# Attention on one core: the value products of two key tiles issued together at every second step, with four probability buffers

**Profiler page.** How to read it: one execution, slowest core, us unless ns; L and a number is a source line. 1 busy time by engine, 2 the same in 40 slices (tenths; PEclk the granted TensorE clock), 3 DMA queues, 4 the chain that set the end, 5 groups by cost and what they waited for, 6 DMA issues and landing times.

```text
span 445.0 us, 6566 instructions
## 1 busy us (share of the span) xinstructions
PE 401.5 (90%) x1971; PEld 184.4 (41%) x1971; DVE 330.9 (74%) x709; ACT 243.0 (55%) x432; POOL 89.8 (20%) x82
## 2 busy tenths in 40 slices
PE   8198998989985899999988999998999998989986
PEld 4045647474473523433522334542343542233334
DVE  4955897989746798676778877788887777888223
ACT  1014253431543116777665787666788657667742
POOL 2950313113035101043101125101024300000000
PEclk9789899999997999999998999999999999999999
DMA  8910000000056401036611026632024552000101
GB/s 244 380 66 2 0 25 0 24 1 1 1 177 178 145 24 50 2 119 192 193 46 28 1 74 184 195 100 74 1 71 135 179 162 73 1 1 1 49 0 47
DMA packets 25768, 36.08 MB, mean 81 GB/s; under 512 B 2120, under 2 KB 21000, under 8 KB 25744
## 3 DMA queue, kind: packets, MB, share of 16 engines
q1 hardware_dynamic: 25744, 35.79, 25.7%
HBM read 20.96 MB, written 14.69 MB: 80 GB/s over the span
## 4 chain that ended last, share of the span: by engine, by line
PE 62%; DVE 20%; issue 7%; ACT 6%; POOL 3%; DMA 1%; SPq 0%; DVEq 0%; ACTq 0%; POOLq 0%
PE ps L1381 12%; PE ps L1205 12%; PE ps L1365 9%; PE ps L1336 9%; DVE row_max L990 8%; PE ps L1191 4%; PE ps L1199 3%; DVE stats L802 2%; PE ps L1176 2%; PE ps L1251 2%; ACT probs L658 2%; POOL rstd L473 2%; PE ps L1395 1%; DVE xn_in L825 1%; DVE xn_mid L825 1%
## 5 line engine op out<-in xcount | busy, mean ns | idle before, releaser
L990 DVE TENSOR_REDUCE row_max<-ps 128x1 f32<-128x512 f32 x256 | 167.5, 686 | 45.0 <-PE ps L1336 44.2
L658 ACT ACTIVATE probs<-ps 128x512 f32<-128x512 f32 x256 | 142.3, 595 | 64.0 <-PE ps L1365 63.3
L1336 PE MATMUL ps<-k_stack,q_stack 99*128 99x512 bf16 x256 | 98.5, 385 | 7.5 <-DVE row_max L990 5.7
L1365 PE MATMUL ps<-q_stack,k_stack 101*128 101x512 bf16 x256 | 96.5, 383 | 5.0 <-ACT probs L658 5.0
L1381 PE MATMUL ps<-probs,v 128*32 128x512 f32 x512 | 70.9, 612 | 0.0
L1365 PEld LDWEIGHTS ps<-q_stack,k_stack 101*128 101x128 bf16 x256 | 24.5, 97 | 66.2 <-ACT probs L658 36.2
L1336 PEld LDWEIGHTS ps<-k_stack,q_stack 99*128 99x128 bf16 x256 | 25.0, 98 | 55.7 <-DVE row_max L990 38.3
L471 POOL TENSOR_TENSOR var_eps<-mean_var,eps_col 128x4 f32<-128x4 f32 x15 | 3.0, 199 | 193.3 <-DVE mean_var L809 193.3
L1205 PE MATMUL ps<-w_out,tanh_h 128*128 128x256 f32 x128 | 30.6, 380 | 0.2
L1114 PE MATMUL ps<-zeros 128*128 128x512 bf16 x87 | 27.7, 416 | 1.2 <-DVE zeros L749 1.2
L1205 PE MATMUL ps<-w_qv,xn_t 128*128 128x512 f32 x64 | 28.8, 592 | 0.0
(11 more groups left out here) (135 smaller groups left out, 519.0 us busy)
## 6 DMA issues: line engine op xcount, KB each, us to landing
scratch<-qk_part SPq DMA_DIRECT2D x16, 384.0 KB, 3.2
q_stack<-scratch SPq DMA_DIRECT2D x16, 384.0 KB
k_stack<-scratch SPq DMA_DIRECT2D x16, 384.0 KB
scratch<-qk_part SPq DMA_DIRECT2D x16, 256.0 KB, 2.5
scratch<-qk_part SPq DMA_DIRECT2D x16, 128.0 KB, 1.8
x<-in_x SPq DMA_DIRECT2D x1, 1536.0 KB, 13.6
out<-x SPq DMA_DIRECT2D x3, 512.0 KB, 3.2
mask_wide<-in_mask_BxSx_fk SPq DMA_DIRECT2D x4, 256.0 KB, 3.2
```

The source lines that it names most:

```text
L658: nc.scalar.activation(probs[:, s % PROBS, hh, :], ps[:, SCORES + u % 3, :], ACT.Exp).then_inc(probs_ready.sem, 1)
L990: nc.vector.tensor_reduce(row_max[:, g, n, m:m + 1], ps[:, MAXIMA + i % 2, :], AX.X, ALU.max).then_inc(a_read.sem, 1)
L1336: mm(ps[:, MAXIMA + i % 2, :], q_stack[0:K_MAX, h, n * P:(n + 1) * P], k_stack[0:K_MAX, h, :], start=True, stop=True).then_inc(a_ps.sem, 1)
L1365: mm(ps[:, SCORES + u % 3, :], k_stack[0:K_EXP, g * HG + hh, m * P:(m + 1) * P], q_stack[0:K_EXP, g * HG + hh, :], start=True, stop=True). ...
```

**Old kernel.**

- executions: 445.46, 445.7 and 449.43 us, median 445.7
- span of the profiled execution, from its first to its last instruction: 445.0 us; the nearest of the executions is 445.46
- TensorE matmuls busy: 401.5 us (90%)
- VectorE busy: 330.9 us (74%)
- ScalarE busy: 243.0 us (55%)
- chain that ended last, by engine: PE 62%, DVE 20%, issue 7%, ACT 6%
- value products (L1381), 512 instructions: 70.9 us busy, 12% of the chain
- from 200 to 250 us: PE 46.92, DVE 38.73, ACT 33.53 us busy
- from 300 to 350 us: PE 46.61, DVE 41.65, ACT 37.58 us busy
- mean granted TensorE clock: 0.973 of full speed

**Reference program.**

```python
def _L1_cond_ref(x, emb, src_mask, norm_w, norm_b, q_w, q_b, ...):
    Bx, Tx, Dx = x.shape                              # 4, 512, 256
    xn = layer_norm(x, norm_w, norm_b)
    q = (xn @ q_w + q_b).reshape(Bx, Tx, H, -1)       # H = 16
    k = (xn @ k_w + k_b).reshape(Bx, Tx, H, -1)
    att = jnp.einsum('bnhl,bmhl->bnmh', q, k)
    ...
    att = jax.nn.softmax(att, axis=2)
    v = ((xn @ v_w + v_b) * src_mask[:, :, None]).reshape(Bx, Tx, H, -1)
    y = jnp.einsum('bnmh,bmhl->bnhl', att, v).reshape(Bx, Tx, Dx)
    ...                                               # norm, scale and shift, silu, projection
    return x + h
```

**Modification.** Nothing is computed differently. `weigh` is called for two steps one after the other at every even step from the third, in place of once per step; the last two of a batch come at step 0 of the next turn, or in `last_post`. The probabilities get four buffers in place of two. Two tiles of layer 0 move into the room that this makes. ScalarE's waits for a free buffer and for finished products are written in terms of `PROBS` and the count of finished products and follow.

```diff
-PROBS = 2
+PROBS = 4
...
-        q_t = sb("q_t", [P, KT, T])
-        k_tok = sb("k_tok", [P, NT, D])
+        q_t = in_probs(8, KT).rearrange("p (f t) -> p f t", t=T)
+        k_tok = in_probs(10, 2).rearrange("p (n d) -> p n d", d=D)
...
-                nc.scalar.copy(k_tok[:, :, :], ps[:, bank:bank + 2, :]).then_inc(k_tok_ready.sem, 1)
+                nc.scalar.copy(k_tok, ps[:, bank:bank + 2, :]).then_inc(k_tok_ready.sem, 1)
                 act.wait_ge(q_t_ps.sem, q_t_ps.at(b, 1))
-                nc.scalar.copy(q_t[:, :, :], ps[:, q_bank:q_bank + 2, :]).then_inc(q_t_ready.sem, 1)
+                nc.scalar.copy(q_t, ps[:, q_bank:q_bank + 2, :]).then_inc(q_t_ready.sem, 1)
...
                         if hh == 1:
 
-                            if att_b is not None and s >= 1:
+                            if att_b is not None and s >= 2 and s % 2 == 0:
+                                weigh(att_b, s - 2)
                                 weigh(att_b, s - 1)
                             if post is not None and s == 0:
+                                weigh(post, STEPS - 2)
                                 weigh(post, STEPS - 1)
...
             def last_post():
                 b = B - 1
+                weigh(b, STEPS - 2)
                 weigh(b, STEPS - 1)
```

**Estimate beforehand.** TensorE was taken to set the pace in layer 1's steps with side work, VectorE sharing it in the few without. 445.7 - 5 (passages saved) + 2 (longer block) = 443; predicted 443.0 us, range 436.5 to 449.0.

**After the run.** Slower: a run takes 3.0% more time than it did.

The changed kernel took 460.25 us (median of four executions, 457.84 to 462.21) against 445.94 us before (445.46 to 449.43). The ratio is 1.0296, 95% interval 1.0249 to 1.0343: slower by 3%, some 14 us. The profiled execution spans 457.6 us, 12.6 us more than the one before.

The account below looks back on a forecast made before the run.

Parts of the forecast that it names:

- What entering and leaving a group of value products costs, 7 us over 32 pairs: Layer 1, TensorE: filling and draining cost some 0.22 us per group; two groups in a row pay once, saving 7 us.
- Three quarters of it on the path that sets the end, 5 us gained: Layer 1: of the 7 us of TensorE time saved, three quarters shorten the kernel, 5 us.
- The price of the longer block without scores and maxima, 2 us: Block grows from 1.1 to 2.0 us; VectorE starves 0.6 us more per pair, only in steps without side work: 2 us.
- No cost or gain of weight from the buffers: Layer 1: the two more probability buffers remove no wait of weight; no time was counted for them.
- The strongest way to the other side, 452 us: Block starves VectorE or ScalarE in half or more of 32 pairs, 10 us and more; only 3 us saved: 452 us.

**Why the prediction was wrong.**

The main cause of the outcome: with both groups of value products in one step, TensorE gives ScalarE and VectorE nothing for 1.95 us, every second step becomes 0.85 us or more longer, and the step without a group mostly does not become shorter by as much, since there ScalarE or VectorE set a part of the time. With two heads put back between the groups and everything else kept, the kernel took 445.26 us, beside 447.39 us for the kernel before and 460.25 us for the pairs.

- **What entering and leaving a group of value products costs, 7 us over 32 pairs: right.** A pair takes 1.95 us and two single groups 2.18 us, 0.23 us saved per pair.
- **Three quarters of it on the path that sets the end, 5 us gained: wrong.** In the third batch's turn, with products of zeros holding up TensorE's clock, the even steps grew by 7.75 us and the odd ones shrank by 5.38 us; had TensorE set the time in all of them, it would have been 6.9 and 8.7. Only steps 8 and 9 together gained, 10.04 us to 9.33; steps 4 and 5 came out level. The 5 us rested on totals: that ScalarE and VectorE wait for TensorE far more than its matmuls for them is true of the sums, but the rows it was read from show one direction only. This is the other one in the kernel before, from 165 us on:

```profile
PEld ps L1365 <- ACT probs L658: 36.2, 47, 1.4
...
PEld ps L1336 <- DVE row_max L990: 30.4, 64, 1.6
...
PE ps L1365 <- ACT probs L658: 5.0, 9, 1.0
```

The first two are idle times ahead of weight loads that a reader released; a matmul can still run in them, so they are no loss of as many us, but they show how often a reader has the last word (111 times). The third is idle time of the matmuls themselves, and 4.5 of its 5.0 us lie in steps 7 and 15, two of the steps that lost a group.
- **The price of the longer block without scores and maxima, 2 us: wrong, and this is the step that turned the sign.** It was limited to the steps without side work (projections and transposes) and to VectorE. But side work loads ScalarE too (scaling, tanh, casts): from the first exponential behind the block of step 6 to the first score of step 8 it is 4.40 us before and 4.39 us after, one group less or not. The pair cost 14.3 us as it was, 10.6 us with VectorE's maxima halved and 4.4 us with the exponentials halved as well. As an estimate: had all 7.4 us of saving reached the end, the block would have cost 12.6 (the growth of the span) + 7.4 - 3.5 (the clock, see below), some 16 us and not 2.
- **The clock was left out.** The longer waits in steps 0 and 1 cost TensorE half its clock twice for 7 us. With products of zeros in these waits the kernel took 455.55 us, and steps 0 to 3 of two turns took 5.1 us less. Before, one such fall cost 1.6 us (steps 2 and 3 take 9.85 us with it and 8.27 without), so of the 12.6 us between the two profiled spans some 3.5 us are clock and some 9 us the readers, by this count. With four buffers and single groups an execution had two such stretches and still spanned only 445.1 us, so the share of the clock is good to a us or two.
- **No cost or gain of weight from the buffers: right.** Four buffers and the moved tiles with single groups took 446.81 us, beside 447.39 us before.
- **The strongest way to the other side, 452 us,** had the mechanism, VectorE or ScalarE starved in half or more of the pairs at 10 us and more, but reached its time with a saving of only 3 us and without the clock; on TensorE the saving came in full, and the time still went beyond it.

Of the 4.4 us left with both readers halved, two parts can be named: TensorE's matmuls stood idle 3.3 us more for the row of maxima of the next head group, which is transposed behind the two groups, and one turn, with a stretch at half clock in it, was 1.3 us longer than the next. What stays open is how these and ScalarE's other work share it exactly, and whether the length of the block or the uneven share of the steps weighs more: the run with two heads between the groups changed both.

**What to carry to other kernels.**

Bundling like products on TensorE saves its passages (0.23 us here) but takes the feed from the engines behind it for as long as the bundle lasts; compare that length with what lies ready for them (two maxima of 0.69 us and three scores of 0.6 us here, against 1.95 us), and for every reader with all the work in its order, not for the busiest one alone. Count a saving step by step: work taken out of a step whose length another engine sets may be worth nothing (0 of 1.09 us in step 7 here), and the same work put into the next step can cost in full (0.86 us here). Where a wait on TensorE grows, look at its granted clock right behind it.

**What the runs showed of the hardware.**

The granted clock fell to half although no single wait of TensorE was long: 1.15, 0.76 and 0.93 us within the 9 us up to the fall at 242 us (the last runs just past it), with 0.60 us busy in the last 2 us, and it stayed down while TensorE was busy 6.67 of 7 us. With nine products of zeros in these waits it stayed at full. Ten executions of the kernel with two heads between the groups lie between 441.23 us and 452.1 us, and the longer ones have the lower mean clock: 0.976 in four of up to 444.93 us, 0.965 in three from 447.86 to 449.75 us, 0.958 in the longest. Where the clock fell in them was seen in one alone, and 441.23 and 444.93 us stand at the same mean clock, so it is not the whole of the spread.
